# Deformable sampling: the weights' write to the scratch moves from SyncE's queue to ScalarE's, and the exponentials go in front of the hats

**Trace summary.** How to read it: one execution, slowest core, us unless ns; L and a number is a source line. 1 busy time by engine, 2 the same in 40 slices (tenths; PEclk the granted TensorE clock), 3 DMA queues, 4 the chain that set the end, 5 groups by cost and what they waited for, 6 DMA issues and landing times. The chain is left out here.

```text
span 7474.2 us, 179904 instructions
## 1 busy us (share of the span) xinstructions
PE 5389.9 (72%) x66770; PEld 4301.0 (58%) x66770; DVE 4610.0 (62%) x9867; ACT 3105.4 (42%) x6093; POOL 2061.0 (28%) x1846
## 2 busy tenths in 40 slices
PE   5773554444545757777779987476888888887999
PEld 3442443333433434444459985355777777776999
DVE  4775776767774755555556652134666666665666
ACT  2333443434432235555532222024666666663222
POOL 2445766666662310101011110001111111111111
PEclk7886777777777989999989998688999999998999
DMA  4223444444443210000011113642000000001111
GB/s 99 80 83 94 139 137 134 138 135 138 139 135 92 88 48 22 24 23 24 21 42 39 44 33 55 121 65 62 15 15 15 15 15 15 15 15 36 40 44 37
DMA packets 415948, 473.27 MB, mean 63 GB/s; under 512 B 233236, under 2 KB 370617, under 8 KB 405067
## 3 DMA queue, kind: packets, MB, share of 16 engines
q1 hardware_dynamic: 415371, 466.06, 23.1%
HBM read 297.07 MB, written 181.69 MB: 64 GB/s over the span
## 5 line engine op out<-in xcount | busy, mean ns | idle before, releaser
L1178 PE MATMUL sa_y_ps<-sa_band,sa_v 64*32 64x112 f32 x25088 | 668.3, 369 | 858.6 <-DMA sa_v<-xp 834.7
L828 POOL TENSOR_TENSOR sa_part<-sa_hat,sa_hatm 112x400 f32<-112x400 f32 x1008 | 1054.4, 1084 | 533.0 <-DVE sa_hatm L990 533.0
L1178 PEld LDWEIGHTS sa_y_ps<-sa_band,sa_v 64*32 64x32 f32 x25088 | 560.0, 127 | 965.7 <-issue 951.2
L1567 ACT ACTIVATE m_hT<-m_hp,m_b 128x448 f32<-128x448 f32 x504 | 320.3, 636 | 748.6 <-PE m_hp L102 538.9
L1001 DVE TENSOR_TENSOR sa_wt_ps<-sa_wt_ps,sa_part 112x400 f32<-112x400 f32 x1008 | 580.4, 576 | 26.2 <-ACT sa_wt_ps L1120 11.1
L100 PE MATMUL m_yp<-m_w_high,m_h_high 128*112 128x256 f32 x1792 | 506.1, 282 | 0.0
L101 PE MATMUL m_yp<-m_w_low,m_h_high 128*112 128x256 f32 x1792 | 502.1, 280 | 0.0
L102 PE MATMUL m_yp<-m_w_high,m_h_low 128*112 128x256 f32 x1792 | 502.0, 280 | 0.0
L100 PE MATMUL sp_g_ps<-sp_x_high,sp_wq_high 128*128 128x260 f32 x1176 | 402.9, 343 | 123.0 <-ACT sp_kB L2955 107.3
L2798 POOL TENSOR_TENSOR sp_rstd<-sp_mv,sp_half 128x1 f32<-128x1 f32 x98 | 54.0, 551 | 1290.3 <-DVE sp_mv L2848 1290.3
L1135 ACT ACTIVATE sa_yT<-sa_y_ps,sa_sides 128x224 f32<-128x224 f32 x112 | 50.1, 447 | 811.0 <-PE sa_y_ps L1178 811.0
(11 more groups left out here) (249 smaller groups left out, 14130.3 us busy)
## 6 DMA issues: line engine op xcount, KB each, us to landing
sa_band<-sheets SPq DMA_DIRECT2D x448, 154.0 KB, 3.0
sheets<-sa_wt SPq DMA_DIRECT2D x224, 171.5 KB
sa_band<-sheets SPq DMA_DIRECT2D x224, 112.0 KB, 2.7
m_xt<-one SPq DMA_DIRECT2D x56, 448.0 KB
two<-m_yo SPq DMA_DIRECT2D x56, 448.0 KB
sa_band<-sheets SPq DMA_DIRECT2D x224, 98.0 KB, 3.0
om<-fr_oms SPq DMA_DIRECT2D x14, 1512.0 KB, 6.9
sa_om<-om SPq DMA_DIRECT2D x112, 189.0 KB, 3.0
```

The source lines that it names most:

```text
L828: pool.tensor_tensor(part[:, two, k].rearrange("p s (t g) -> p s t g", g=GROUPS), gx.to_broadcast(shape), gy.to_broadcast(shape), ALU.mult ...
L1178: ins = pe.matmul(to[:, c], v_sb[rows, (q + dx) % RING, group * GC:(group + 2) * GC], band[rows, q % 2, :, at:at + 2].rearrange("p y g -> ...
L1567: nc.scalar.activation(hT[:, c], hp[:, (k * HC + c) % 4, 0:MT], ACT.Gelu, bias=b1_sb[:, c:c + 1]).then_inc(h_ready, 1)
```

**Timings so far.**

- Time, median of 3 runs: 7473.86 us (7470.82 to 7488.56)
- Profiled execution, its own time: 7475.77 us
- Its span in the trace: 7474.2 us
- TensorE matmul busy: 5389.9 us (72%)
- VectorE busy: 4610.0 us (62%)
- ScalarE busy: 3105.4 us (42%)
- GpSimd busy: 2061.0 us (28%)
- Sampling's matmuls (L1178): 668.3 us busy, 858.6 us idle just before them

**Task.**

```python
def _dcnv3_core(x, offset, mask):
    ...
    px = gx + dx + off[..., 0]
    py = gy + dy + off[..., 1]
    ...
    for cx, cy in ((x0, y0), (x0 + 1, y0), (x0, y0 + 1), (x0 + 1, y0 + 1)):
        wgt = (1 - jnp.abs(pxf - cx)) * (1 - jnp.abs(pyf - cy))
        valid = ((cx >= 0) & (cx < W) & (cy >= 0) & (cy < H)).astype(x.dtype)
        idx = (jnp.clip(cy, 0, H - 1).astype(jnp.int32) * W + jnp.clip(cx, 0, W - 1).astype(jnp.int32))[..., None]
        v = jnp.take_along_axis(xg, idx, axis=1)
        acc = acc + (wgt * valid)[..., None] * v
    mf = flat(mask)[..., None]
    out = (acc * mf).reshape(B, H * W, K, G, GC).sum(axis=2)
    return out.reshape(B, H, W, C)

def _dcn(x, ...):
    xp = x @ w_in + b_in
    ...
    offset = x1 @ w_off + b_off
    mask = jax.nn.softmax((x1 @ w_mask + b_mask).reshape(B, H, W, G, K), axis=-1)
    y = _dcnv3_core(xp, offset, mask)
    return y @ w_out + b_out
```

**Patch.** The function `spread_out`, which issues the two scratch writes of a column, goes from SyncE's program to ScalarE's. There it stands at the end of `evict`, behind the eviction and the clearing of the PSUM bank; its waits, its addresses and its semaphores are the same. SyncE keeps the values, the offsets, the input, the stores and the band reads. ScalarE does a column's exponential ahead of its hats. VectorE adds tap 4 ahead of the product of hats and mask (`weigh`), where it stood behind it.

```diff
--- before.py
+++ after.py
@@ -720,16 +720,6 @@
                     sp.dma_start(v_sb[b * APART:(b + 1) * APART, slot], bass.AP(xp.tensor, first, [[C, PIECE], [PIECE * C, STEP], [1, C]]))\
                         .then_inc(v_ready[slot], 16)
 
-            def spread_out(g, q):
-
-                wait(sp, evicted, g + 1)
-
-                wait(sp, band_ready[q % 2], (g // 2) * (BANDS * 16))
-                for b in range(2):
-                    to = (q % 2) * SHEET + b * APART * LINE
-                    sp.dma_start(bass.AP(sheets.tensor, to, [[LINE + ROW, SIDE], [LINE, SPAN], [1, ROW]]),
-                                 wt[b * SIDE:(b + 1) * SIDE, q % 2].rearrange("p y x g -> p y (x g)")).then_inc(sheet_ready[q % 2], 16)
-
             def fold_back(g, q):
 
                 wait(sp, y_made, g - 1)
@@ -772,8 +762,6 @@
                     if ahead:
                         load_om(*ahead)
                     ahead = near(n, j, 1)
-                    if ahead:
-                        spread_out(*ahead)
                     later = not (isinstance(n, int) and n == 0)
                     if later and j == 0:
                         store(n - 1, 0)
@@ -795,7 +783,6 @@
             for g in range(5):
                 load_om(g, g)
             sp.wait_ge(emptied, 1)
-            spread_out(0, 0)
             fold_back(0, 0)
             walk(body, enter)(sp)
             for a in range(2):
@@ -1066,8 +1053,8 @@
                     tap(2)
                     do(divide, 3)
                     tap(3)
+                    tap(4)
                     do(weigh, 3)
-                    tap(4)
                     do(take, -2)
                     tap(5)
                     do(measure, -2)
@@ -1114,6 +1101,16 @@
                 act.wait_ge(centred, g + 1)
                 act.activation(mask[:, q], mask[:, q], ACT.Exp).then_inc(exped, 1)
 
+            def spread_out(g, q):
+
+                wait(act, evicted, g + 1)
+
+                wait(act, band_ready[q % 2], (g // 2) * (BANDS * 16))
+                for b in range(2):
+                    to = (q % 2) * SHEET + b * APART * LINE
+                    act.dma_start(bass.AP(sheets.tensor, to, [[LINE + ROW, SIDE], [LINE, SPAN], [1, ROW]]),
+                                 wt[b * SIDE:(b + 1) * SIDE, q % 2].rearrange("p y x g -> p y (x g)")).then_inc(sheet_ready[q % 2], 16)
+
             def clear(g):
 
                 wait(act, evicted, g)
@@ -1127,6 +1124,7 @@
                 act.activation(wt[:, q % 2].rearrange("p y x g -> p x y g"), cells.rearrange("p x (y g) -> p x y g", g=GROUPS),
                                ACT.Copy).then_inc(evicted, 1)
                 clear(g + 1)
+                spread_out(g, q)
 
             def take(g, q):
                 act.wait_ge(y_made, g + 1)
@@ -1136,15 +1134,15 @@
 
             def body(n, h):
                 for j in range(COLS):
-                    for step, d in ((weigh, 3), (exp, 3), (take, 0), (evict, 2)):
+                    for step, d in ((exp, 3), (weigh, 3), (take, 0), (evict, 2)):
                         at = near(n, j, d)
                         if at:
                             step(*at)
 
             clear(0)
             for g in range(3):
+                exp(g, g)
                 weigh(g, g)
-                exp(g, g)
             for g in range(2):
                 evict(g, g)
             walk(body)(act)
```

**Estimate beforehand.** The prediction took VectorE to pace ordinary columns (12.3 us each) and SyncE's queue to bind around stores and input loads. Ordinary columns 35, input loads 84 and stores 28 us sum to 147 us less, about 7327 us, range 7240 to 7450 us.

**After the run.** The kernel now needs 0.57% less time.

The changed kernel takes 7433.34 us (median of 4 runs, 7429.22 to 7446.57), the kernel before in the same job 7481.20 us (7470.82 to 7488.56). The ratio is 0.9943, with a 95% interval of 0.9929 to 0.9957: about 43 us faster, where 147 us were forecast.

What follows compares the result with a forecast made beforehand.

Steps and rivals of the forecast that it cites:

- Ordinary columns: Sampling columns paced by VectorE at 12.3 us: fall to 11 to 11.5 us, 0.6 us each over some 56, 35 us.
- the exponential's wait: In ordinary columns, VectorE's 1.4 us wait for the exponential behind 3.7 us of hats: claimed to end.
- the ring through the scratch: Eviction, clear, write, bands, product: about 22 us for two columns, so an ordinary column falls to 11 to 11.5 us only.
- the write does not come as late as before: Ordinary columns' scratch write, forecast to start no sooner: 0.8 us after the eviction before, the same behind the clear.
- Input loads: In 28 columns with an input load, the write starts about 3 us sooner, off the store's queue: 3 us each, 84 us.
- Stores: In 28 store columns, the stores are issued about 1 us sooner: 28 us.
- the 16.4 us of waiting behind a store: TensorE's wait for bands behind the stores, 16.4 us: claimed to be mostly the transfers' own and to stay.
- The other side: Scratch packets slow band reads 0.5 us a column, ScalarE's issues delay evictions, nothing won around stores and loads: about 7530 us; slower 0.10.

**Why the prediction had the right sign and more than three times the size.**

**The cause of the 43 us.** In an ordinary column the scratch write, which the bands wait for and, behind them in SyncE's queue, the values that TensorE needs, had two paths to it of nearly the same length: VectorE's taps, late because it waited 1.4 us a column for an exponential behind the hats, and SyncE's queue, which issued values and offsets first. The change shortens both. With the order of the operations changed alone (the exponentials ahead of the hats, tap 4 ahead of the product with the mask), the eviction followed ScalarE's take after 0.4 instead of 2.8 us, but the write came 2.5 instead of 0.5 us behind the eviction, and the kernel took 7473.7 us against 7476.5: nothing (ratio 0.9985 to 1.0005). With the queue changed alone, the exponential came later still, the eviction 4.0 us behind the take, and the kernel was 0.28% slower (0.18 to 0.38%). Only together do they bring the write from 3.3 to 0.7 us behind the take, apart from the eviction itself, and the ring of two columns (take, eviction, write, bands and values, product, next take of the same buffer) from 24.4 to 22.1 us. These are means for column 8n + 5 of each group of eight columns, 8n to 8n + 7. Its ring saves 2.2 us in each of 14 groups, 31 us, and that is nearly the whole of the 33 us by which the traced stage is shorter, the 0.57%.

**Ordinary columns, 35 us forecast: about right in size, in part by luck.** The forecast said that the exponential's wait would go, that the ring through the scratch of about 22 us for two columns would then bind, and took 0.6 us for each of 56 columns. The wait is 0.0 us after 177.6, and the ring is 22.1 us. But the 56 columns did not gain alike. In eight columns 2.2 us are won in the two intervals from the take of 8n + 3 to that of 8n + 5, 31 us in all, 1.1 us a column for 28 columns. The other 28, the intervals from 8n + 2 and from 8n + 7, grew by 1.6 and 2.4 us, as told below. Twice the gain in half the columns makes the same sum by chance. One step of it was wrong: the write does not come as late as before. It is issued 0.1 us behind the eviction, beside the clear, not behind it. And one thing was missing: VectorE gained only 0.3 us of the 1.4. In the timelines it went from 12.3 to 12.0 us from join to join, mostly because two operations on the mask grew, in the mean from 0.50 to 0.91 and from 0.30 to 0.52 us. They can be seen to end with a product of GpSimd. Timelines of the changed kernel, one such product of GpSimd (1439.40 to 1439.44 us), then VectorE:

```profile
1438.48 1.03 POOL L815 TENSOR_TENSOR sa_part<-sa_hat,sa_hatm 112x400 f32<-112x400 f32 x1
...
1438.73 0.94 DVE L954 TENSOR_TENSOR sa_mask<-sa_om,sa_most_g 112x144 f32<-112x144 f32 x1
1439.59 0.44 DVE L992 SCALAR_TENSOR_TENSOR sa_yT<-sa_y_ps,sa_sides,sa_yT 128x224 f32<-128x224 f32 x1
```

The product ends at 1439.50 us, and VectorE's operation 0.17 us later, at 1439.67. It is the same 0.16 to 0.17 us in each of the 99 of 106 mask subtractions that took over 0.55 us and of the 64 of 106 mask products that took over 0.40 us, from 720 to 2320 us. The 42 mask products that stayed at 0.30 us had no product of GpSimd beside them. The Trainium skill, "SBUF — State Buffer", section "SBUF: two separate sides", states that an operation of VectorE with two SBUF inputs and one of GpSimd that reads SBUF take a shared port pair by an exclusive lock, one waiting for the other to finish. The trace agrees with it by these 0.16 to 0.17 us. The growth comes with the new order: with the order alone changed the two operations took 0.94 and 0.50 us, with the queue alone 0.48 and 0.30. No run took GpSimd's products away, so their part in it rests on the trace alone.

**Input loads, 84 us forecast: the step that failed.** The forecast said that a write 3 us sooner, and off the store's queue, would have landed when SyncE comes to the bands, and would win 3 us in each of 28 columns (inside the stage they are 26). The write did come 3.4 to 3.7 us sooner behind its eviction. But it had not landed: from write to bands it took 13.3 and 13.7 us instead of 10.4 and 10.7, and SyncE's wait for the sheets rose from 243.0 to 280.3 us. In both kernels the write landed only behind the store's last packet, 5.5 us behind it before and 4.1 us in the changed kernel, in the mean of 26 stores. So the column behind a load came 1.4 to 1.8 us earlier.

Then the next interval grew by 1.6 and 2.4 us, and nothing was left: the two intervals together are 0.2 and 0.6 us longer than before. The next column doesn't hang by the one that came early. It hangs by the ring from the column two before it, the one that ended the store's stall. From the take of column 8n + 1 this ring took 22.3 us before and 22.5 after, from that of 8n + 6 23.8 and 24.4 us. From 8n + 1 the eviction follows the take after 0.35 us in both kernels, so nothing else holds it. The write comes 0.9 us sooner behind the eviction, but from the write to the product it takes 13.8 us instead of 12.6. The forecast used this ring for ordinary columns only. With bands read from the sheet of two columns earlier, which never wait for their own write, those two pairs fell from 22.5 and 24.4 us to 17.8 and 20.7, which shows that the ring held them. With the stores split in both kernels, the change is still worth 38.9 us and not more; as this takes the stall out of both, it doesn't tell how much of the 84 us the stores alone cost.

**Stores, 28 us forecast: this failed too.** They were to start 1 us sooner, each for 1 us of gain. Those of step 8n + 5 did start sooner behind ScalarE's last take (3.5 us instead of 5.2), those of step 8n did not (6.8 us instead of 6.2). It won next to nothing: the two intervals behind stores sum to 47.1 us, 47.4 before, about 4 us in all. It was right that the 16.4 us of waiting behind a store are mostly the transfers' own, and their cause is the shape of the transfer. The output is shifted by three rows, so a store has 53 rows of 4 KB; split into 48 and 5 rows, with the same bytes, the changed kernel fell from 7433 to 7190 us. A store's packets of 4 KB then took 3.8 us instead of 18.8, with 6.8 under way at a time instead of 1.01. The Trainium skill, "DMA: Bandwidth & Descriptors", section "Why a DMA increments its semaphore by 16 and not by 1", states that a transfer runs on the largest number of engines up to 16 that divides the slowest dimension longer than 1 of both its access patterns. Worked out from that, it is one for 53 rows and 16 for 48. The 1.01 packets under way agree, and so do the 13 to 50 GB/s that all transfers together reached while these stores were under way.

**The other side.** The forecast's strongest objection was that the write's packets on a second queue slow the band reads, "which are nearly always last to arrive", by 0.5 us a column. That reading of the rows was wrong: the values, issued behind the bands, arrive last in 99 of 104 columns of the kernel before. From the bands' issue to the product's start it did take longer, 12.1 us instead of 11.4 in the mean of all eight columns, most of it in 8n + 6, behind a store (19.4 instead of 16.9), and in 8n (12.2 instead of 11.0). In the five columns 8n + 2 to 8n + 5 and 8n + 7 the bands landed 7.9 us after their issue instead of 7.8. How much of the rest is the second queue, and how much that the bands are issued at another time, no run separates.

**What to carry to other kernels.**

When an operation waits for two things that arrive within a microsecond of each other, price a change by the later of the two that remains; each half of this change was worth nothing or less alone, and together they gave 0.57%. When one stage of a ring over two buffers comes early, ask what the stage after it hangs by: here that was the column two before, and what was won behind a stall was given back in the next interval. And look at the outermost count of a slow transfer before moving it in a queue: 53 rows as 48 and 5 were worth 244 us, over five times the change itself. And read which input ends a wait before naming it: here it was the values, issued behind the bands, and not the bands.

**What was not expected of the hardware.**

- ScalarE issued a transfer while its own previous instruction was running: the clear ran from 1451.30 to 1452.13 and the two writes behind it in the program were issued from 1451.38 to 1452.19. The next activation started 0.20 us (median) behind the end of the clear; before, it started 0.06 us ahead of that end.
- A write issued 3.4 to 3.7 us sooner behind its eviction, on another queue than the store's, still landed behind that store's last packet. A queue of its own did not keep the sheets clear of it; with the store split, 13.3 us from write to bands became 5.2.
- A store with 53 rows of 4 KB moved them one after the other, 1.01 packets under way on the average; as 48 and 5 rows 6.8 were.
- Small operations of VectorE doubled in time when their place against GpSimd's moved, 0.30 to 0.68 us in the timeline for the mask's product, with no change in their own data. With the order of ScalarE's and VectorE's steps changed alone it took 0.50 us in the mean, with the queue changed alone 0.30 as before. VectorE's busy time over the whole kernel rose from 4610.0 to 4679.1 us while its waits fell.
